# One transformer layer on eight cores: attention's per-step work dealt out anew, an earlier load for Wo's first quarter, rope tables in four pieces

### What is the reference?

```python
# x: (4, 2048, 2048) f32; 32 query heads, 8 key/value heads of 64; hidden size 5632
q, k, v = heads(x @ Wq), heads(x @ Wk), heads(x @ Wv)
q, k = rope(q), rope(k)                      # k, v repeated 4 times over the heads
scores = causal(einsum('bhqd,bhkd->bhqk', q, k) / sqrt(64))
out = einsum('bhqk,bhkd->bhqd', softmax(scores), v)
x = layernorm(x + merge(out) @ Wo)
W = lambda wq, s: (wq.astype(f32) - 128.0) * s[:, None]
gate, up = silu(x @ W(wq_gate, s_gate).T), x @ W(wq_up, s_up).T
return layernorm(x + (gate * up) @ W(wq_down, s_down).T)
```

### What does the change do?

In a pair, the products with V move to steps 6, 7, 8, 12, 13, 14 and 16, and those of units 15, 16 and 17 go to the next pair's step 1; the projection's slots move to steps 0, 2 to 5 and 8 to 11. At a step, products with V now come before the projection's slots. VectorE does the mask of unit 14 before the second half's rope input, and the mask of units 15 to 17 before its rope output. The tiles at `L_` are laid out anew, so that Wo's first quarter lies on the `Wq` buffers and its load waits for the last projection (`s_q` 32), no longer for the last rope (`s_rd` 48). In the last pair 23 matmuls of Wo (15 of tile 0, 8 of tile 1) stand between the scores, before 15. The first loads of Wg and Wu, at the place of the rope tables, wait for `s_rd` 48, before for `s_y` 8. The rope tables come in four pieces of 512 positions: the first behind the seventh piece of x's first block (before: both whole tables behind the fourth), the others behind x's second block.

```diff
--- before.py
+++ after.py
@@ -55,12 +55,15 @@
 NM = len(MASKED)
 R = 8
 
-PV_AT = {6: [0, 1, 2, 3, 4], 12: [5, 6], 13: [7, 8], 14: [9, 10], 15: [11, 12], 16: [13], 17: [14, 15]}
-
-
-Q_AT = {2: (0, 4), 3: (4, 8), 4: (8, 12), 5: (12, 16), 6: (16, 18), 7: (18, 22), 8: (22, 26), 9: (26, 29),
-        10: (29, 32)}
-WO_AT = {7: (0, 4), 8: (4, 8), 9: (8, 12), 10: (12, 15)}
+PV_AT = {6: [0, 1], 7: [2, 3], 8: [4], 12: [5, 6], 13: [7, 8], 14: [9, 10, 11], 16: [12, 13, 14]}
+PV_NEXT = [15, 16, 17]
+
+
+Q_AT = {0: (0, 4), 2: (4, 8), 3: (8, 12), 4: (12, 16), 5: (16, 20), 8: (20, 22), 9: (22, 26), 10: (26, 29),
+        11: (29, 32)}
+
+WO_AT = {8: (0, 0, 4), 9: (0, 4, 8), 10: (0, 8, 12), 11: (0, 12, 15), 15: (1, 0, 4), 17: (1, 4, 8)}
+WO_FROM = {0: 15, 1: 8}
 
 SEQ = [(0, 0), (1, 0), (0, 1), (1, 1)] + [(c, th) for c in range(2, NH) for th in range(2)]
 DONE = [max(q for q, s in enumerate(SEQ) if s[0] == c) + 1 for c in range(NH)]
@@ -142,15 +145,15 @@
         Tmp = [at(f"Tmp{i}", E_ + 12 * KB + i * 2 * KB, 512, F32) for i in range(2)]
 
         L_ = E_ + 16 * KB
-        Wq = [at(f"Wq{i}", L_ + i * 4 * KB, 2048, BF16) for i in range(3)]
-        qT = [at(f"qT{i}", L_ + 12 * KB + i * 2 * KB, NO, BF16) for i in range(2)]
-        Sh = [at(f"Sh{i}", L_ + 16 * KB + i * 2 * KB, 512, F32) for i in range(2)]
-        T1 = [at(f"T1{i}", L_ + 20 * KB + i * 2 * KB, 512, F32) for i in range(2)]
-        Tr = at("Tr", L_ + 24 * KB, 512, F32)
-        RB = at("RB", L_ + 26 * KB, 512, F32)
+        Wq = [at(f"Wq{i}", L_ + (i + 1) * 4 * KB, 2048, BF16) for i in range(3)]
+        qT = [at(f"qT{i}", L_ + 16 * KB + i * 2 * KB, NO, BF16) for i in range(2)]
+        Sh = [at(f"Sh{i}", L_ + 20 * KB + i * 2 * KB, 512, F32) for i in range(2)]
+        T1 = [at(f"T1{i}", L_ + 24 * KB + i * 2 * KB, 512, F32) for i in range(2)]
+        Tr = at("Tr", L_ + 28 * KB, 512, F32)
+        RB = at("RB", L_ + 30 * KB, 512, F32)
         Xb = at("Xb", L_, ND * NO, BF16)
 
-        Wo = [at(f"Wo{i}", o, ND * 512, BF16) for i, o in enumerate((T_, K_, V_, E_))]
+        Wo = [at(f"Wo{i}", o, ND * 512, BF16) for i, o in enumerate((L_, K_, V_, E_))]
         Wg = [at(f"Wg{i}", o, 2048, BF16) for i, o in enumerate((T_, T_ + 8 * KB, K_))]
         Wu = [at(f"Wu{i}", o + 4 * KB, 2048, BF16) for i, o in enumerate((T_, T_ + 8 * KB, K_))]
         Wd = [at(f"Wd{i}", (O_ + i * 4 * KB) if i < 8 else E_ + (i - 8) * 4 * KB, 2048, BF16)
@@ -165,7 +168,8 @@
         with ExitStack() as ps:
             Pt = [ps.enter_context(nc.psum_tensor(f"Pt{i}", [128, 1024], BF16)) for i in range(8)]
 
-        s_tab, s_scal, s_const, s_sd = (sem(n) for n in ("tab", "scal", "const", "sd"))
+        s_scal, s_const, s_sd = (sem(n) for n in ("scal", "const", "sd"))
+        s_tab = [sem(f"tab{i}") for i in range(4)]
         s_wk = [sem(f"wk{i}") for i in range(8)]
         s_wv = [sem(f"wv{i}") for i in range(8)]
         s_x0 = [sem(f"x0{i}") for i in range(8)]
@@ -291,9 +295,10 @@
         def dve_kv(v):
             v.memset(Vst[:].rearrange("p (k e c) -> p k e c", e=3, c=64)[:, :, 1:2, :],
                      1.0).then_inc(s_one, 1)
-            v.wait_ge(s_tab, 32)
             for r in range(16):
                 nb, j = r // 4, r % 4
+                if j == 0:
+                    v.wait_ge(s_tab[nb], 32)
                 v.wait_ge(s_k, r + 1)
                 cos = Ck[:, nb * 512:(nb + 1) * 512].rearrange("p (s c) -> p s c", c=512)
                 sin = Sk[:, nb * 512:(nb + 1) * 512].rearrange("p (s c) -> p s c", c=512)
@@ -352,9 +357,14 @@
             return mm
 
         def pe_attn(t):
+            t.wait_ge(s_vcp, 16)
             for p in range(NP):
                 for u in range(NU):
                     pe_scores(t, p, u)
+                    if u == 1 and p >= 1:
+                        pe_pv(t, p - 1, PV_NEXT)
+                    if u in PV_AT:
+                        pe_pv(t, p, PV_AT[u])
                     if u in Q_AT and p < NP - 1:
                         lo, hi = Q_AT[u]
                         if lo == 0:
@@ -370,17 +380,12 @@
                         if hi == 32:
                             mm.then_inc(s_q, 2)
                     if u in WO_AT and p == NP - 1:
-                        if u == 7:
+                        if u == 8:
                             t.wait_ge(s_wo[0], 16)
                             t.wait_ge(s_rope, 3 * 48)
-                        pe_wo_tile(t, 0, 0, range(*WO_AT[u]))
-                    if u == 1 and p == 0:
-                        t.wait_ge(s_vcp, 16)
-                    if u == 1 and p >= 1:
-                        pe_pv(t, p - 1, [16, 17])
-                    if u in PV_AT:
-                        pe_pv(t, p, PV_AT[u])
-            pe_pv(t, NP - 1, [16, 17])
+                        tt, lo, hi = WO_AT[u]
+                        pe_wo_tile(t, 0, tt, range(lo, hi))
+            pe_pv(t, NP - 1, PV_NEXT)
 
         def act_attn(a):
             for p in range(NP):
@@ -440,14 +445,13 @@
                     dve_q_in(v, p + 1, 0, Pq[0][:])
                     dve_q_out(v, p + 1, 0)
                 dve_mask(v, p, 13)
+                dve_mask(v, p, 14)
                 if p < NP - 1:
                     dve_q_in(v, p + 1, 1, Pq[1][:])
-                dve_mask(v, p, 14)
-                dve_mask(v, p, 15)
+                for u in range(15, 18):
+                    dve_mask(v, p, u)
                 if p < NP - 1:
                     dve_q_out(v, p + 1, 1)
-                dve_mask(v, p, 16)
-                dve_mask(v, p, 17)
             dve_norm(v, NP - 1, 1)
 
 
@@ -487,7 +491,7 @@
                     t.wait_ge(s_res, k - 7)
                 if k == 31:
                     t.wait_ge(s_xba, 1)
-                pe_wo_tile(t, fq, tt, range(15 if k == 0 else 0, 16)).then_inc(s_y, 1)
+                pe_wo_tile(t, fq, tt, range(WO_FROM.get(k, 0), 16)).then_inc(s_y, 1)
                 if fq == 3 and tt >= 2:
                     pe_tr(t, tt - 2)
 
@@ -723,7 +727,7 @@
                 if p >= 3:
                     g.wait_ge(s_q, 2 * (p - 2))
                 g.dma_start(Wq[p % 3][:], wq_d[p]).then_inc(s_wq[p % 3], 16)
-            g.wait_ge(s_rd, 48)
+            g.wait_ge(s_q, 32)
             g.dma_start(Wo[0][:], wo_d[0]).then_inc(s_wo[0], 16)
             g.wait_ge(s_s, NU * NP)
             g.dma_start(Wo[1][:], wo_d[1]).then_inc(s_wo[1], 16)
@@ -732,7 +736,7 @@
             g.dma_start(Wo[3][:], wo_d[3]).then_inc(s_wo[3], 16)
             for c in range(3):
                 if c == 0:
-                    g.wait_ge(s_y, 8)
+                    g.wait_ge(s_rd, 48)
                 elif c == 2:
                     g.wait_ge(s_y, 16)
                 g.dma_start(Wg[c][:], wg_d[c]).then_inc(s_wg[c], 16)
@@ -751,9 +755,14 @@
 
         @block.sync
         def _(sy):
-            sy.wait_ge(s_x0[3], 16)
-            for dst, src in ((Ck, ck_d), (Sk, sk_d)):
-                sy.dma_start(dst[:], src).then_inc(s_tab, 16)
+            for nb in range(4):
+                if nb == 0:
+                    sy.wait_ge(s_x0[6], 16)
+                if nb == 1:
+                    sy.wait_ge(s_x[3], 16)
+                cs = slice(nb * 512, (nb + 1) * 512)
+                sy.dma_start(Ck[:, cs], ck_d[:, cs]).then_inc(s_tab[nb], 16)
+                sy.dma_start(Sk[:, cs], sk_d[:, cs]).then_inc(s_tab[nb], 16)
             for dst, src in ((Sg, sg_d), (Su, su_d)):
                 sy.dma_start(dst[:], src).then_inc(s_scal, 16)
             sy.wait_ge(s_q, 32)
```

### What did one profiled run look like?

One profiled execution on the slowest core, in us unless ns is written; L12 is line 12 of the kernel. 1 busy time (PEld: TensorE's weight loads), 2 busy tenths in 40 slices (PEclk: granted clock), 3 DMA queues, 4 the chain that ended last, 5 costly groups with the idle time before them and its releaser, 6 DMA issues.

```text
span 1539.7 us, 21633 instructions; the slowest of 8 cores (1534.7 to 1539.7 us)
## 1 busy us (share of the span) xinstructions
PE 1485.5 (96%) x7904; PEld 662.4 (43%) x7904; DVE 712.6 (46%) x1230; ACT 402.6 (26%) x436; POOL 108.4 (7%) x194
## 2 busy tenths in 40 slices
PE   5899999999997999999999999999999999999997
PEld 2344344443442445444444444444444444444443
DVE  0244677777774535422255222255222255222287
ACT  0101888888886005210100101000110000011022
POOL 6000000000000000111000111000011000111000
PEclk9899999999998999999999999999999999999999
DMA  9960110111006980466600655600665500566123
GB/s 169 162 96 14 29 27 17 29 29 29 15 1 152 205 191 1 68 118 116 123 1 1 121 109 107 115 1 2 122 123 106 100 1 14 110 122 123 28 82 137
DMA packets 39268, 120.01 MB, mean 78 GB/s; under 512 B 3712, under 2 KB 12032, under 8 KB 37376
## 3 DMA queue, kind: packets, MB, share of 16 engines
q0 software_dynamic: 32992, 98.68, 36.6%
q1 hardware_dynamic: 6176, 19.97, 3.8%
HBM read 208.91 MB, written 8.39 MB: 141 GB/s over the span
## 4 chain that ended last, share of the span: by engine, by line
PE 84%; DMA 4%; ACT 4%; DVE 4%; issue 2%; POOL 1%; DVEq 0%; ACTq 0%; POOLq 0%
PE Bk L574 39%; PE Bk L608 15%; PE Po L337 8%; PE Bk L470 7%; PE Ps L316 4%; ACT ExpT L392 4%; PE Pq L349 4%; PE Bk L200 3%; PE Bk L193 3%; DMA Xf<-x 3%; DVE X L670 1%; DVE Tmp L667 1%; DMA Wo<-wo 1%; DMA Wd<-wd 1%; DVE Stat L523 1%
## 5 line engine op out<-in xcount | busy, mean ns | idle before, releaser
L574 PE MATMUL Bk<-Xb,Wg 128*128 128x512 bf16 x1408 | 318.3, 379 | 1.4 <-DVE Wg L540 1.4
L574 PE MATMUL Bk<-Xb,Wu 128*128 128x512 bf16 x1408 | 318.3, 379 | 0.0
L608 PE MATMUL Bk<-Wd,At 128*128 128x512 bf16 x1408 | 304.5, 379 | 0.0
L392 ACT ACTIVATE ExpT<-Ps 128x1024 bf16<-128x1024 f32 x288 | 284.7, 1025 | 67.9 <-PE Ps L316 63.1
L638 DVE SCALAR_TENSOR_TENSOR At<-Bk,Su,Gs 128x512 bf16<-128x512 f32 x88 | 66.1, 751 | 441.1 <-PE Bk L574 438.1
L618 ACT ACTIVATE Gs<-Bk,Sg 128x512 bf16<-128x512 f32 x88 | 60.5, 687 | 764.8 <-PE Bk L574 764.8
L574 PEld LDWEIGHTS Bk<-Xb,Wg 128*128 128x128 bf16 x1408 | 137.6, 98 | 167.3 <-issue 1.8
L608 PEld LDWEIGHTS Bk<-Wd,At 128*128 128x128 bf16 x1408 | 137.8, 98 | 166.1
L574 PEld LDWEIGHTS Bk<-Xb,Wu 128*128 128x128 bf16 x1408 | 137.8, 98 | 165.8
L337 PE MATMUL Po<-ExpT,Vst 128*128 128x512 bf16 (+3 forms) x768 | 149.6, 331 | 0.7 <-DVE ExpT L410 0.5
L667 DVE TENSOR_TENSOR Tmp<-Bk,SdB 128x512 f32<-128x512 f32 x128 | 88.2, 689 | 89.6 <-PE Bk L608 89.0
(11 more groups left out here) (63 smaller groups left out, 722.9 us busy)
## 6 DMA issues: line engine op xcount, KB each, us to landing
Wg<-wg POOLq DMA_DIRECT2D x44, 512.0 KB, 8.3
Wu<-wu POOLq DMA_DIRECT2D x44, 512.0 KB, 10.6
Wd<-wd POOLq DMA_DIRECT2D x44, 512.0 KB, 6.4
Wq<-wq POOLq DMA_DIRECT2D x16, 512.0 KB, 5.9
Wo<-wo POOLq DMA_DIRECT2D x4, 2048.0 KB, 24.0
X<-xt SPq DMA_DIRECT2D x4, 2048.0 KB, 39.4
out<-X SPq DMA_DIRECT2D x7, 1024.0 KB, 4.1
Xf<-x POOLq DMA_DIRECT2D x12, 512.0 KB, 55.8
```

The source lines that it names most:

```text
L392: a.activation(ExpT[:, (n % R) * 1024:(n % R + 1) * 1024], Ps[n % 2][:], AF.Exp, bias=np.float32(EXPB), scale=np.float32(0.125)).then_inc( ...
L574: mm = t.matmul(out[:], w[:, dc * 128:(dc + 1) * 128], Xb[:, dc * NO + th * 512: dc * NO + (th + 1) * 512], start=(dc == 0), stop=(dc == 15))
L608: mm = t.matmul(Bk[4 + k % 4][:], At[s][:, tt * 128:(tt + 1) * 128], Wd[s][:, fq * 512:(fq + 1) * 512], start=(s == 0), stop=(s == GRP - 1))
```

### How long did it take before?

| what | before |
|---|---|
| time, median of 3 | 1540.31 us (1539.59 to 1540.51) |
| profiled execution, its own time | 1541.25 us |
| span of the slowest core | 1539.7 us |
| PE busy, share of the span | 1485.5 us, 96% |
| DVE, ACT busy | 712.6 us, 402.6 us |
| q1 (hardware) queue, all transfers | 19.97 MB in 3.8% of 16 engines' span |
| PE busy and granted clock, 260 to 300 us (attention) | 38.81 of 40 us, 1.00 |
| PE busy and granted clock, 460 to 500 us (last pair) | 31.87 of 40 us, 0.83 |
| granted clock, 476 to 480 us and 488 to 492 us | 0.50 and 0.58 |

### What happened to the run time?

Change in run time: -0.45%.

The changed kernel takes 0.9955 of the time of the one before, with a 95% interval of 0.9943 to 0.9967: about 7 us less than 1540 us, where 26 us were forecast. Two of its six executions took 1,706 and 1,710 us, with four cores at a granted clock of 0.87 to 0.89; the ratios leave out such slow executions of any kernel, the medians do not (1533.69 us here; the four others alone give 1532.9), so it is the ratios that are compared.

What follows compares the result with a forecast made beforehand. TensorE, busy for 96% of the span, was taken to bound the kernel, with its waits and slow clock to be won: 13 + 11 + 4 - 2 = 26 us saved from 1540 us, so 1514 us, range 1506 to 1526.

Steps and rivals of the forecast that it cites:

- The pairs: Middle pairs of 21.36 us: filling steps 0 and 11 and splitting step 6's batch saves 0.85 us each, 13 us over 15.
- what the empty steps cost: Steps 15 and 17 of a pair, left empty: an unsized cost, taken off the 0.85 us a pair before reaching 13 us.
- The last pair: Last pair, 33.1 us to 22: the wait for Wo and second half-clock stretch go, the first may remain; 11 us saved.
- The start: TensorE's 20.4 us wait for x: the tables' later three quarters, 1.5 MB, leave that stretch; 4 us saved.
- The loss forecast for Wo's second quarter: Load of Wo's second quarter has less time before it is wanted: 2 us lost.
- The rival: Tighter masks and normalisation make TensorE wait at steps 1, 6 and 12, 3 us more a pair: 1555 us; slower 0.03.

### Why was the prediction right about the side and wrong about the size?

**The main cause.** The new deal is the new placing of the products with V, of the projection's slots and of VectorE's work over the steps of a pair. The other parts of the change made the kernel 11.5 us faster, and the new deal took back some 5, which leaves the 7 us measured. With the old deal put back into the changed kernel, it takes 0.9925 of the time of before (1528.22 us), against 0.9955 for the whole change: the early loads of Wo's first quarter and of Wg and Wu, the matmuls of Wo between the last pair's scores and the tables in pieces give the 11.5 us together. With the new deal alone the kernel before becomes slower, 1545.08 us, ratio 1.0035. How the 11.5 us divide over the other parts was read from traces; no run took one of them away.

**The pairs: the step that failed.** The prediction took 0.85 us from each pair, 13 us in all, because the new deal fills the two empty steps 0 and 11 and breaks up the batch of five products. A middle pair went from 21.37 to 21.55 us instead, and on the slowest core the 15 pairs together lost 1.3 us. What the old waits gave back was sized about right: the two new waits of 0.53 and 0.57 us, less the 0.18 by which the pair grew, leave 0.9 us. The step that failed is that the waits which the new deal makes were put at almost nothing. They are two.

- *The normalisation, 0.5 us a pair.* Before, the first half's products ended in step 6, and the projection slots of steps 7 to 10 and the wait at step 11 covered VectorE's 4.1 us (285.96 to 290.10 in the lines below this list; step 12's scores started at 290.50). Now they end in step 8, with steps 9 to 11 behind, and step 12 takes 1.82 us where step 13 with the same work takes 1.29. With the division left out, so that the normalisation took 1.4 us, step 12 fell to 1.29 us and the pair to 21.02 us, and the kernel took 0.9889 of the time of before. The old deal's pair stayed at 21.37 us when the same was done to it. So the new deal is the shorter one by 0.35 us a pair if the normalisation is short, and the longer one by 0.18 as it is: this wait turned its sign.
- *The exponentials, 0.57 us a pair.* The three products at step 14, with nothing at 15, hold the next scores back and leave ScalarE dry for 0.70 us; step 17 then takes 0.79 us for 0.22 us of scores. The prediction named "what the empty steps cost" and set it too low. Moving one product from step 14 to 15 gave nothing (a pair of 21.59 us): 0.17 us less at steps 17 and 0, where the three products of step 16 now held ScalarE up, and one more turn between scores and products. What this wait costs as a whole was read from the trace and not taken away by a run.

The products of step 6 and the normalisation behind them, before:

```profile
283.43 2.35 PE L337 MATMUL Po<-ExpT,Vst 128*128 128x512 bf16 x16
...
285.96 0.72 DVE L417 STREAM_TRANSPOSE Tr<-Po 64x512 f32<-64x512 f32 x1 [1.99 <-PE Po L337]
...
289.41 0.69 DVE L427 TENSOR_TENSOR AoT<-Po,RB 64x512 bf16<-64x512 f32 x1
```

Both waits resist a small shift. With two slots moved from step 5 to later steps, step 12 became 0.44 us shorter and step 6 grew by 0.30, since a pair has two normalisations and the 32 slots are the cover of both; the pair went only to 21.42 us. The four slots that the new deal puts at step 0 stand outside both stretches.

**The last pair: right mechanism, half the size.** The forecast was 33.1 us down to 22. It became 27.9, 5.2 us less. The 5.15 us of waiting for Wo went entirely, and one of two stretches at about half clock with it. But the other stayed, as was allowed for (granted clock 0.59 from 476 to 480 us and 0.56 from 480 to 484), and step 7 alone, 1.30 us in other pairs, took 482.58 - 480.22 = 2.36 us in it. The new deal has its part: with the old deal put back the last pair takes 25.6 us. What holds the rest up was not taken apart by a run. And the term was too narrow: another 3.2 us came behind the last pair, where eight matmuls of Wo were already done and a wait of 1.4 us for the first dequantised Wg went.

**The start: right in the mean, not for the slowest core.** The forecast was 4 us from 1.5 MB of tables moved out of the way. With the old deal put back, which has the same start as before but for the tables, the first scores come at 142.6 us in the mean of the eight cores against 146.7, and at 144.4 against 148.0 on the last of them: the forecast size. In the changed kernel's own profiled execution they come at 142.3 us instead of 148.0 on core 6, at 143.9 instead of 146.6 on core 0, but at 148.2 instead of 146.3 on core 7, where x's second block came late (3.18 us of waiting) and the clock then fell to half. The slowest core is the metric, and there the start gave nothing in this execution; 0.9 us of it is the wait for V that the new deal put ahead of the first scores. TensorE now catches up with x's second block on seven of eight cores (waits of 1.5 to 3.2 us), so what the tables gave is limited by the next load.

**The loss forecast for Wo's second quarter, 2 us, did not come.** The trace has no wait for Wo.

**The rival.** The mechanism named for the slower side, TensorE waiting for masks and normalisation, did act, at 0.5 us a pair and not the 3 us that it would have taken. (Three us in each of 15 pairs, with all terms of the sum as forecast, would give about 1,559 us and not the 1,555 put down.)

**Where the error lies.** On the slowest core the pairs were forecast to save 13 us and lost 1.3: 14 of the 19 us that are missing. The sum of the other terms was 11 + 4 - 2 = 13 us, and the kernel with the old deal put back measured 11.5. That this comes so near is in part luck: its last pair saved 7.5 us and not 11, and the difference is made up by some 3 us behind the last pair that nobody forecast and by a loss of 2 us that did not come.

### What carries over to other kernels?

Filler work on the busy engine is also cover for other engines' chains. Before filling an empty step, write down for each chain (here two normalisations of 4.1 us in a pair, and the exponential two steps back) which filler runs between its start and its use; moving filler out of that stretch gives the wait back. That the bounding engine is busy for 96% of the span does not say that the remaining waits can be removed one by one, and two parts of a change with opposite signs are only seen when one is undone.

### What did the runs show of the hardware?

A turn from scores to products with V and back costs TensorE about 0.22 us: a step of scores and four slots, all in 64-row tiles, takes 1.08 us (280.82 to 281.90 in the changed kernel's pair), and a step of scores and four full-height matmuls takes 1.29 (292.69 to 293.98), at the same number of columns. The Trainium skill (TensorEngine Tiling (Array Packing), Key Properties) says that a change of tiling mode drains the engine. The trace agrees with it by this difference of 0.22 us, though no run shows that the drain is the cause. It is about the 0.20 us by which steps 14 and 15 grew when one product was moved to the empty step 15, and that is why the move did not pay.

The granted clock fell to 0.50 on core 7 between 55 and 60 us, after waits of 1.93 and 3.18 us for weights and for x with 1.9 us of work between them, and the block behind took 16.87 us. Cores 1 and 5, which waited 2.93 and 2.86 us for x, took 15.66 us for this block, and cores 0, 3, 4 and 6, which waited 1.5 to 1.9 us, took 13.97. The wait of 3.18 us on core 7 thus cost about 6.
